# Four slots for x, adjacency and hub rows, requested three and four pairs ahead

### What is the reference?

```python
# layer 0, per graph
deg = sum(adj, axis=-1)
agg = (adj @ x) / max(deg, 1e-6)
x1 = layernorm(x + relu(concat(x, agg) @ W0.T))          # W0: 256 x 512
# layer 1: two hypergraph convolutions, hidden size 512
def hconv(x, W, b):
    H = (adj != 0); w = adj[0]                           # w: the hub row, node 0's
    Dn = 1 / (H @ w); Be = 1 / H.sum(axis=0)             # 0 where the sum is 0
    return Dn * (H @ (Be * (H.T @ (x @ W.T)))) + b
h = layer_norm(relu(hconv(x1, W1, b1)), gamma, beta)
x2 = x1 + hconv(h, W2, b2) + x1
out = layernorm(x2)
```

### What was edited?

x_sb, adj_sb and hub_sb get four slots. At the head of step c the queue now asks first for x of pair c+3 and then for adjacency and hub rows of pair c+4; before, it asked for adjacency and hub rows of c+3 and then x of c+2. Ahead of the steps x 2 and adjacency 2 and 3 are asked for, behind a wait for the second weights of layer 1. The hub rows of both graphs come by one transfer, so that an adjacency semaphore counts two arrivals and not three. The bf16 edges keep two slots. All readers follow the new slots and counts; of those, only some are shown.

```diff
+    AHEAD = 4
...
-        x_sb = sb("x_sb", [P, 2, 2, D])
-        adj_sb = sb("adj_sb", [P, 2, 4, P])
-        hub_sb = sb("hub_sb", [P, 2, 2, P])
+        x_sb = sb("x_sb", [P, AHEAD, 2, D])
+        adj_sb = sb("adj_sb", [P, AHEAD, 4, P])
+        hub_sb = sb("hub_sb", [P, AHEAD, 2, P])
...
+        def arrivals(i, c):
+
+            return UNROLL // AHEAD * 16 * i + 16 * (c // AHEAD + 1)
+
...
             def load_adj(i, c):
-                slot = c % 2
-                if later(i, c, 2):
-                    sp.wait_ge(s_adj_n, nth(i, c - 2, 2, 1))
+                slot = c % AHEAD
+                if later(i, c, AHEAD):
+                    sp.wait_ge(s_adj_n, nth(i, c - AHEAD, 2, 1))
                 sp.dma_start(adj_sb[:, slot, 0:2], adj_d[UNROLL * i + c]).then_inc(s_adj_in[slot], 16)
-                for g in range(2):
-                    row = adj_d[UNROLL * i + c, 0:1, g, :].to_broadcast([P, P])
-                    sp.dma_start(hub_sb[:, slot, g], row).then_inc(s_adj_in[slot], 16)
+                rows = adj_d[UNROLL * i + c, 0:1].to_broadcast([P, 2, P])
+                sp.dma_start(hub_sb[:, slot], rows).then_inc(s_adj_in[slot], 16)
...
             def load_x(i, c):
-                slot = c % 2
-                if later(i, c, 2):
-                    sp.wait_ge(s_pre1, nth(i, c - 2, 2, 1))
+                slot = c % AHEAD
+                if later(i, c, AHEAD):
+                    sp.wait_ge(s_pre1, nth(i, c - AHEAD, 2, 1))
                 sp.dma_start(x_sb[:, slot], x_d[UNROLL * i + c]).then_inc(s_x_in[slot], 16)
...
+            sp.wait_ge(s_w_in[2], 16)
+            load_x(0, 2)
             load_adj(0, 2)
+            load_adj(0, 3)
 
             def step(i, c):
                 if live(i, c + 3):
-                    load_adj(i, c + 3)
-                if live(i, c + 2):
-                    load_x(i, c + 2)
+                    load_x(i, c + 3)
+                if live(i, c + 4):
+                    load_adj(i, c + 4)
...
             def mark_edges(i, c):
 
-                slot = c % 2
-                dve.wait_ge(s_adj_in[slot], 3 * loads(i, c))
+                slot = c % AHEAD
+                dve.wait_ge(s_adj_in[slot], 2 * arrivals(i, c))
...
             def turn_x(i, c):
-                slot = c % 2
-                pe.wait_ge(s_x_in[slot], loads(i, c))
+                slot = c % AHEAD
+                pe.wait_ge(s_x_in[slot], arrivals(i, c))
```

More of the change, by code:

```diff
@@ L164, in gnn_hypergraph_kernel @@
         s_centred = sem("w2_centred")
-        s_x_in = [sem(f"x_in{i}") for i in range(2)]
-        s_adj_in = [sem(f"adj_in{i}") for i in range(2)]
+        s_x_in = [sem(f"x_in{i}") for i in range(AHEAD)]
+        s_adj_in = [sem(f"adj_in{i}") for i in range(AHEAD)]
         s_stored = [sem(f"stored{i}") for i in range(2)]
@@ L376, in pick @@
             def pick(i, c):
-                slot = c % 2
-                pool.wait_ge(s_adj_in[slot], 3 * loads(i, c))
+                slot = c % AHEAD
+                pool.wait_ge(s_adj_in[slot], 2 * arrivals(i, c))
                 pool.wait_ge(s_edges, nth(i, c))
-                nc.gpsimd.tensor_tensor(adj_sb[:, slot, 2:4], edges[:, slot], hub_sb[:, slot], ALU.mult)\
+                nc.gpsimd.tensor_tensor(adj_sb[:, slot, 2:4], edges[:, c % 2], hub_sb[:, slot], ALU.mult)\
                     .then_inc(s_picked, 1)
@@ L440, in scale_adj @@
                 for g in range(2):
-                    nc.scalar.activation(adj_n[:, g], adj_sb[:, c % 2, g], ACT.Copy, scale=recips[:, g:g + 1])\
+                    nc.scalar.activation(adj_n[:, g], adj_sb[:, c % AHEAD, g], ACT.Copy, scale=recips[:, g:g + 1])\
                         .then_inc(s_adj_n, 1)
@@ L579, in mark_edges @@
                     dve.wait_ge(s_picked, nth(i, c - 2))
-                nc.vector.tensor_scalar(edges[:, slot], adj_sb[:, slot, 0:2], 0.0, None, ALU.not_equal)\
+                nc.vector.tensor_scalar(edges[:, c % 2], adj_sb[:, slot, 0:2], 0.0, None, ALU.not_equal)\
                     .then_inc(s_edges, 1)
@@ L585, in sum_adj @@
                 dve.wait_ge(s_picked, nth(i, c))
-                nc.vector.tensor_reduce(sums[:, :], adj_sb[:, c % 2], AX.X, ALU.add).then_inc(s_sums, 1)
+                nc.vector.tensor_reduce(sums[:, :], adj_sb[:, c % AHEAD], AX.X, ALU.add).then_inc(s_sums, 1)
             def invert_sums(i, c):
@@ L674, in add_y @@
             def add_y(i, c):
-                dve.wait_ge(s_x_in[c % 2], loads(i, c))
+                dve.wait_ge(s_x_in[c % AHEAD], arrivals(i, c))
                 for g in range(2):
@@ L679, in add_y @@
                     nc.vector.scalar_tensor_tensor(
-                        out=pre1[:, g], in0=ps_y[g][:, 0:D], scalar=0.0, in1=x_sb[:, c % 2, g],
+                        out=pre1[:, g], in0=ps_y[g][:, 0:D], scalar=0.0, in1=x_sb[:, c % AHEAD, g],
                         op0=ALU.max, op1=ALU.add).then_inc(s_pre1, 1)
```

### What does the profiler show before the change?

How to read it: one execution, slowest core, us unless ns; L and a number is a source line. 1 busy time by engine, 2 the same in 40 slices (tenths; PEclk the granted TensorE clock), 3 DMA queues, 4 the chain that set the end, 5 groups by cost and what they waited for, 6 DMA issues and landing times.

```text
span 451.0 us, 10190 instructions
## 1 busy us (share of the span) xinstructions
PE 427.3 (95%) x3053; PEld 396.3 (88%) x3053; DVE 374.7 (83%) x1229; ACT 288.5 (64%) x686; POOL 232.7 (52%) x334
## 2 busy tenths in 40 slices
PE   4889989799999999999999999999999999999992
PEld 3679889699999999999999999999999999999991
DVE  2677868779889988899889888898898879988775
ACT  2656556466766676767666777766666766766572
POOL 2136525644456655654456556555557555445541
PEclk9999989989999999999999999999999999999998
DMA  5312442642232254233223342222233333341102
GB/s 157 111 49 59 34 76 44 73 60 60 64 89 71 72 78 81 50 82 67 74 71 76 71 82 58 69 77 70 70 76 70 80 50 73 80 63 40 36 24 71
DMA packets 49069, 31.09 MB, mean 69 GB/s; under 512 B 11277, under 2 KB 48537, under 8 KB 49049
## 3 DMA queue, kind: packets, MB, share of 16 engines
q1 hardware_dynamic: 48224, 29.80, 31.9%
q10 hardware_dynamic: 824, 1.05, 0.8%
HBM read 22.42 MB, written 8.42 MB: 68 GB/s over the span
## 4 chain that ended last, share of the span: by engine, by line
PE 84%; DMA 6%; DVE 3%; SPq 3%; issue 2%; ACT 1%; POOL 0%; POOLq 0%; DVEq 0%
PE bank L893 42%; PE bank L983 20%; PE bank L903 6%; PE bank L964 5%; DMA x_sb<-in_x_dram 4%; PE bank L867 3%; PE bank L991 3%; PE bank L925 3%; DMA hub_sb<-in_adj_dram 2%; SPq L305 2%; PE bank L883 1%; PE bank L886 1%; PE bank L837 0%; SPq L302 0%; DVE q_sb L655 0%
## 5 line engine op out<-in xcount | busy, mean ns | idle before, releaser
L370 POOL TENSOR_TENSOR rstd<-veps,minus_half 128x2 f32<-128x2 f32 x64 | 48.3, 754 | 120.2 <-DVE veps L639 120.2
L456 ACT ACTIVATE h<-bank,vec_cols 128x256 f32<-128x256 f32 x128 | 53.8, 471 | 49.9 <-PE bank L893 49.9
L290 POOL TENSOR_TENSOR h_sq<-h_sq 128x256 f32<-128x256 f32 x62 | 47.3, 784 | 46.8 <-ACT h_sq L464 32.6
L983 PE MATMUL bank<-w2c_high,h_high 128*128 128x258 f32 x256 | 68.3, 293 | 0.2 <-ACT h_high L460 0.2
L983 PE MATMUL bank<-w2c_low,h_high 128*128 128x258 f32 x256 | 65.3, 282 | 0.0
L644 DVE TENSOR_TENSOR h_low<-h,h_high 128x512 fp32r<-128x512 f32 x64 | 44.8, 700 | 15.1 <-ACT h_high L460 12.7
L503 ACT ACTIVATE yb_high<-bank 128x256 fp32r<-128x256 f32 x64 | 24.3, 383 | 45.1 <-PE bank L893 45.1
L893 PE MATMUL bank<-u_t_high,w1t_high 128*128 128x256 f32 x256 | 51.8, 284 | 0.0
L893 PE MATMUL bank<-u_t_low,w1t_high 128*128 128x256 f32 x256 | 51.6, 283 | 0.0
L893 PE MATMUL bank<-u_t_high,w1t_low 128*128 128x256 f32 x256 | 51.5, 283 | 0.0
L983 PEld LDWEIGHTS bank<-w2c_high,h_high 128*128 128x128 f32 x256 | 48.7, 190 | 0.5 <-DVE q_sb L655 0.4
(11 more groups left out here) (105 smaller groups left out, 1122.0 us busy)
## 6 DMA issues: line engine op xcount, KB each, us to landing
x_sb<-in_x_dram SPq DMA_DIRECT2D x32, 256.0 KB
out_dram<-out_sb SPq DMA_DIRECT2D x32, 256.0 KB
adj_sb<-in_adj_dram SPq DMA_DIRECT2D x32, 128.0 KB
hub_sb<-in_adj_dram SPq DMA_DIRECT2D x64, 64.0 KB
dn_wide<-dn_rows SPq DMA_DIRECT2D x30, 128.0 KB, 4.2
w_raw<-in_L_gnn_W_dram ACTq DMA_DIRECT2D x2, 512.0 KB, 8.0
w_raw<-in_L_gnn_W_dram SPq DMA_DIRECT2D x1, 512.0 KB, 4.2
dn_rows<-dn SPq DMA_DIRECT2D x30, 1.0 KB
```

The lines of the kernel that those rows point to most:

```text
L290: ops.tensor_tensor(h_sq2[:, b], h_sq[:, 2 * b], h_sq[:, 2 * b + 1], ALU.add).then_inc(s_h_sq2, 1)
L370: nc.gpsimd.tensor_tensor(rstd, veps[:, :], minus_half[:, :], ALU.pow).then_inc(s_rstd, 1)
L456: nc.scalar.activation(h[:, m], z_banks(i, c)[b][:, (m % 2) * 2 * P:(m % 2 + 1) * 2 * P], ACT.Relu, bias=b1_col[:, m:m + 1]).then_inc(s_h, 1)
L983: mm(ps_q[g][:, 0:D + 2], h_split[part][:, m, g, :], w2c[other][:, m, :], start=((part, m, other) == (HIGH, 0, HIGH)), stop=((part, m) == ...
```

### How fast was the old version?

| | |
|---|---|
| runs, median (lowest to highest) | 450.29 us (447.45 to 450.61) |
| profiled execution | 453.79 us, its span 451.0 us |
| TensorE busy | 427.3 us (95%) |
| VectorE busy | 374.7 us (83%) |
| ScalarE busy | 288.5 us (64%) |
| GpSimd busy | 232.7 us (52%) |
| chain that ended last | PE 84%, DMA 6%, DVE 3%, SyncE's queue 3% |
| HBM traffic | 22.42 MB read, 8.42 MB written |

### What was expected?

TensorE was taken to bound the long middle at 12.73 us a step, leaving only the beginning to gain. 450.3 - 9.25 (stalls) - 0.5 (hub transfer) gives about 440.6, with remaining stalls 441 us, between 437.5 and 446.

### What happened to the run time?

The kernel now needs 0.65% less time.

The changed kernel takes 446.95 us (median of 14 runs, 445.5 to 452.65) and the kernel before 449.5 us beside it (447.45 to 450.97): ratio 0.9935, 95% interval 0.9916 to 0.9954. It is faster, by 0.65%. (Single runs over 1.5% above the fastest of their kernel, here the one of 452.65 us, are left out of all ratios; these are not quotients of the medians.) The traced run of the changed kernel took 448.37 us, its span is 445.6 us.

The account below looks back on a forecast made before the run.

Parts of the forecast that it names:

- 450.3 - 9.25 - 0.5: Whole kernel: time before, less stalls in four early steps, less an earlier hub landing; about 440.6 us, called 441.
- I expect nearly all of it back: Four early steps took 60.17 us against 50.92 undisturbed; nearly all 9.25 us lost around late x would return.
- its other side: Early loads delay last weight block and hub rows, 4 us lost; new degree-spread waits; 455 us. Slower by over 1%: 0.04.
- Perhaps 0.5 us: At the beginning: one hub transfer replacing two issues one request less ahead of the second pair's hub rows; perhaps 0.5 us gained.

### Why was the prediction wrong?

The forecast was 441 us from 450.3, between 437.5 and 446; the measurement is 446.95 from 449.5. The direction was right, the size was not. Steps are counted from 0, and step c starts with the first products of pair c.

**The main cause of what was measured.** TensorE no longer waits for x: two waits, in steps 3 and 5, are gone, and steps 2 to 5 took 53.07 us in the trace and not 60.17. The time fell by only 2.55 us for two reasons that the first pair of traces shows. Step 1 started 2.38 us later than before. And the traced run of the kernel before was 4.3 us slower than its median, that of the changed kernel only 1.4, so 2.9 us of the difference between the traces are not in the medians.

**The step that failed: "450.3 - 9.25 - 0.5".** The 9.25 us were to come back nearly whole, and 0.5 more at the beginning. Between the traces the first term measured 7.1 us, the second a loss of 2.38, and the first had been read in a run that was slower than the median it was subtracted from.

**"I expect nearly all of it back", 9.25 us from the stalls.** The mechanism was right: x asked for behind the adjacency and hub rows, into a slot that had just come free, was late, and with the change it no longer is. In step 5 nearly all is gained (17.62 to 13.33 us), in step 3 less (16.82 to 13.59). There VectorE now waits 0.82 us for the degree row. This is 1 over the node degrees of a pair's graphs, a row that is written to memory, spread to all partitions, and needed to scale the graph operator. The forecast looked only at what TensorE waited for; it named late degree rows just as its other side, at a microsecond in some steps, and did not subtract them.

**What the degree rows cost.** Without their way through memory the changed kernel took 445.58 us where it took 454.87 on the same chip: 9.3 us. Every step from step 6 on then took 12.72 to 12.89 us, and steps 2 to 5 took 51.42. In the first comparison the degree rows explain less: the trace of the changed kernel took 53.07 us for steps 2 to 5 and 307.23 for steps 6 to 29, only 1.65 and 0.48 us more than that run without them (306.75). The two traces may be of different chips, so this is an estimate: some 2 us there. In the three traces with four slots and with the loads asked for ahead of the spread, VectorE's wait for the row in step 3 is there each time, 0.82 to 3.15 us.

**"Perhaps 0.5 us" from one hub transfer.** In the trace this had the wrong sign. Two requests fell away and not one, so the rows of pair 1 were issued 0.95 us earlier, but they landed 1.1 us later (14.55 and 13.45). TensorE then idled 3.7 us where it had idled 1.4. After that its mean granted clock up to step 1 was 0.79, so partly at the lower of its two levels, against 1.00 in the kernel before; step 1 started 2.38 us later. How much of this is the transfer's and how much chance is not shown. In the other traces separate transfers landed at 13.86 to 14.57 us, a merged one at 14.08 to 14.44, and step 1 started at 28.16 to 29.43 and at 28.86 to 30.09. So the forecast started from the earliest beginning of all. With the merged transfer alone put into the kernel before, the ratio was 0.9991 (0.9959 to 1.0023): no gain and no loss.

**The base of the sum.** The loss was read in one run, of 453.79 us, and subtracted from the median of others. Counted from the traced run, the forecast would have been 453.79 - 9.25 - 0.5 = 444.0 for a run that took 448.37. The 4.3 us missing are 2.9 at the beginning and 2.2 in steps 2 to 5, less 0.7 gained later. An estimate says that a median run had less to lose. The shortest times of any trace up to step 2, for steps 6 to 29 and from step 30 to the end add up to 389.6 us. A run of 449.5 us has a span of some 447 to 448, by the differences of 1.9 to 2.8 us between time and span of the changed kernel's runs beside it. That leaves at most 58 us for steps 2 to 5, so some 7 us to be lost there and not 9.25. No such run was traced. Elsewhere the traced runs of the kernel before lost as much as the first or more (60.35 and 62.18 us for steps 2 to 5).

**What stays open.** No run tells whether the four slots or the changed order of requests took the waits for x away. Nor is it shown why the write of 1 KB takes so long. The burst of loads issued right behind it is not the cause: with the loads put behind the spread the queue still took 10.27 us (median of 30 rows) from a write to its spread, against 10.13 with the loads right behind the write. In that run step 3 was clean, but nine later steps waited for the row, and steps 6 to 29 took 318.35 us, against 310.54 on the same chip with the loads ahead of the spread and two hub transfers. The likely reason, worked out from its trace and not tested by itself, is the queue's own round: the wait for the write and the 2.84 us of requests after it come to 13.1 us, and a step is 12.73. The same two medians are 10.31 and 2.80 us in the changed kernel's trace with late rows in its loop, and 9.39 and 3.37 in the first, whose loop is clean.

### What carries over to other kernels?

When a wait of the bottleneck engine is to be removed, look in the same steps for transfers that land just ahead of it: a wait that the profile doesn't list may be hidden behind the one that goes, and its price is best read by taking it out. Subtract a loss read in a trace from that trace's own run, and compare the loss with the spread of the timed runs first. Where a queue waits in order for a short round trip through memory in every step, add up the queue's round and compare it with the step. More lead for such a round trip looks worth trying; no run here tried it.

### What did the runs show of the hardware?

A write of 1 KB from SBUF to memory (256 numbers of 4 bytes) took 9.12 and 11.04 us on the chain until its completion was seen, and the spread of 128 KB after it 7.34 and 7.75 us. Over all 30 rows of a trace, the queue went from a write to its spread in 8.2 to 12.4 us, with the loads right behind the write (median 10.13) and with the loads held back (10.27). The Trainium skill, "DMA: Bandwidth & Descriptors", section "Anatomy of one DMA — SWDGE (gpsimd) path", gives a fixed cost of about 2 us for a transfer issued by GpSimd; these were issued by SyncE beside other traffic, and the traces show several times that.

The kernel before took 449.5 us in the first comparison and 455.64 and 458.61 us on two chips afterwards. The changed kernel took 446.95 in the first comparison and 454.87 on the slower of those chips, and there 445.58 without the degree rows' round trip. So most of its surplus there is waiting for transfers, and no slower arithmetic (an undisturbed step is 12.72 or 12.73 us in all traces).
